# A planner's table of lengths: one flat hand-over replaced by one per engine, and new holding times

## The chip, the cores and the metric

The kernel runs on one core of one Trainium2 chip. The metric is the device time of one execution in microseconds. Before the change the median of three runs is 3795.69 us (3791.31 to 3797.09).

## What is computed

The input x is 8 images of 128 channels and 32 x 32 positions, so 1024 tokens of 128 channels for each image. Three layers follow each other, each with 8 heads of 16 channels:

```
conv: xn = group_norm(x);  w = softmax(q.k / 4) over all 1024 keys;  x = (x + proj(w.v)) / sqrt(2)
attn: t = layer_norm(t);   causal softmax(q.k / 4);                  t = t + proj(ctx)
ffn:  t = layer_norm(t);   t' = t + depthwise_conv3(t);  logits = q.k * 128**-0.5
      idx = top 16 of 1024 logits of each query; softmax over those 16 alone; t = t + wo(out)
```

There are 3 x 8 x 8 = 192 heads, each with a score matrix of 1024 x 1024. In an ffn head the 16 largest scores of each row have to be found before the softmax.

## The kernel before, in words

Each head is 8 steps of 128 keys or queries. Its scores are made twice. TensorE makes a score tile of 128 queries by up to 1024 keys in one of two PSUM buffers ("tile", L1174; in attn heads only the causal part, with a mask added in L1177). VectorE reads it: for conv and attn heads one row maximum ("max", L1092, width 128 x (u + 1) in attn), for ffn heads four passes: "a" finds the 8 largest (L1096), "b" drops them (L1103, it reads the score buffer for the last time and frees it), "c" finds the next 8 (L1107), "d" drops these (L1111). "b" of a tile waits until ScalarE has read the result of the tile two places earlier. ScalarE then makes a mask from the result of "d" ("mask", L952), and GpSimd negates the maxima ("negate", L876 to L882); TensorE transposes these ("max_rows", L1183) and ScalarE copies them into the stacked queries ("maxrow", L957).

Later TensorE makes the scores again, transposed, in blocks of 128 keys by 512 queries ("block", L1200; ffn heads add four matmuls with the mask, L1206, and their first block waits for all 8 masks of the head; attn heads add a causal mask, L1203). Two such blocks alternate in PSUM: a block waits for the exponential of two blocks earlier. ScalarE takes the exponential ("exps", L947), TensorE multiplies it with the values ("values", L1219). At the end of a head come "head_done", "turn", "rows_out", "invert" and "normalise". Around the heads of an image lie a prologue (group norm or layer norm, with "centre", "variance" of 16 small matmuls in L1253, "scale", then the projections of q, k and v) and an epilogue (transposes, the output projection, the residual). They all use one PSUM bank, "side", which each user must wait to see emptied.

The heads run in the order 14 conv, 8 attn, 8 conv, then mixes of one ffn, one or two attn and one conv head (the constant `ORDER`), so selection passes, which only ffn heads have, begin after the first 30 heads and the last heads are ffn alone. The program of each engine is written out in full, and each engine runs its own list in order; semaphores join them.

Those lists come from a planner that runs in Python when the kernel is built, `merge()`. Each engine has several streams of jobs (the blocks, the tiles of ffn heads, the other tiles, the passes a to d in one fixed sequence, the row maxima, the epilogues and so on), each sorted by due step. The planner keeps a clock for each engine. For the head of each stream it works out when it could start: when the engine is free, when its needs are done (`NEEDS`, `FREES`, `needs`), and, on "side", when the bank is emptied. On each engine the job with the smallest sum of start and 0.05 times due step (`EAGER`) is its candidate, and the engine whose candidate starts first gets it. The length of a job is in `LASTS`, or in `length` where it depends on the kind of head. A need counts as met 0.06 us after the job that meets it has ended (`start`); DMA jobs end later by `LATE`. The same pass hands out the two score buffers. A block is due at its step plus 0.1 (`ITEMS`), a tile at the time that `fill_buffers` gives it from the planned sequence of passes.

In the trace's example below, step 441 is the second step of the ffn head number 55; its third block is due at 441.1, and the second tile of the next ffn head, number 58, at 439.59.

```
        for k in needs(name, of, u, n):
            if k not in done:
                return None
            t = max(t, done[k] + 0.06)
        return t
...
                    if t is not None:
                        score = (t + EAGER * item[0], t)
```

Of the kernel before, what the change touches and what calls it, by code (L numbers as in the profile page):

```python
# [14 lines left out]
TILES = T // P  # L15
# [343 lines left out]
for _b in HEAD:  # L359
# [26 lines left out]
    + [(16 * (i - 1), "load", i, 0, 0) for i in range(1, IMAGES)],  # L386
}
LASTS = {
    "block": 0.22, "tile": 0.44, "values": 0.46, "turn": 0.4, "max_rows": 0.5, "transpose_mix": 1.0, "project": 0.9,
    "centre": 0.9, "variance": 0.4, "scale": 0.9, "group": 0.1, "project_q": 0.9, "project_k": 0.9, "project_v": 1.1,  # L390
    "exps": 0.57, "mask": 1.06, "copy": 1.06, "head_done": 0.4, "rows_out": 0.3, "maxrow": 1.02, "mix_out": 0.6,
    "residual": 0.65, "group_out": 1.2, "centred_out": 1.2, "variance_out": 0.2, "scale_out": 0.6, "convolve_own": 3.4,
    "q_out": 0.65, "k_out": 0.65, "v_out": 0.6, "q_upper": 1.06, "k_upper": 1.06, "q_middle": 1.06, "k_middle": 1.06,
    "a": 1.22, "b": 1.29, "c": 1.22, "d": 1.29, "fold": 0.9, "channel_moments": 1.9, "group_variance": 0.5, "group_scale": 0.5,
    "invert": 1.65, "normalise": 0.45, "negate": 1.3, "halve": 2.6, "residual_added": 1.27, "convolve_others": 4.3,
    "variance_eps": 0.2, "rsqrt": 1.65, "gn_rsqrt": 0.6, "diagonals": 1.9, "rescale": 1.27, "q_rest": 2.13, "q_lower": 2.13,
    "k_rest": 2.13, "k_lower": 2.13, "fetch": 0.12, "store_q": 0.2, "store_k": 0.2, "store": 0.1, "load": 0.1,
}
LATE = {"fetch": 3.2, "store_q": 4.0, "store_k": 4.0, "load": 3.0, "store": 3.0}

NEEDS = {
# [33 lines left out]
def merge():  # L435

    streams = {}
    for engine, items in ITEMS.items():
        for item in items + STEPS[engine]:
            at, name, of, u, n = item  # L440
# [15 lines left out]
    free = dict.fromkeys(lists, 0.0)  # L456
    done, order = {}, {e: [] for e in lists}
    buffers, buffer_of, out = [("start", None), ("start", None)], {}, {}
    prologue_order = sorted(PROLOGUES.values(), key=lambda c: c.order)
    emptied = [None]  # L460
    done["start"] = 0.0

    def key(name, of, u, n=0):
        if name == "block" or name == "exps":
            return name, of.g, u, n
        if isinstance(of, Chain):
            return name, of.kind, of.image, u or 0
        return name, of.g if isinstance(of, Head) else of, u
# [95 lines left out]

    def length(name, of, u, n):
        if name == "block":
            return 0.22 if of.kind == "conv" else 0.44 if of.kind == "ffn" else 0.26 - 0.05 * (u % 4) * (n == 0)
        if name == "exps":
            return 0.57 if of.kind != "attn" or (u < 4 and n) else 0.2 + 0.09 * (4 - u % 4)
        if name == "tile":  # L570
            return 0.45 if of.kind != "attn" else 0.15 + 0.05 * u
        if name == "values":
            return 0.54 if of.kind != "attn" else 0.14 + 0.04 * (TILES - u)
        if name == "max":
            return 1.15 if of.kind == "conv" else 0.08 + 0.143 * (u + 1)
        return LASTS[name]

    def start(engine, item):
        at, name, of, u, n = item
        t = free[engine]  # L580
        if name in EMPTIED_BY and emptied[0] is not None:
            if emptied[0] not in done:
                return None
            t = max(t, done[emptied[0]] + 0.06)
        for k in needs(name, of, u, n):
            if k not in done:
                return None
            t = max(t, done[k] + 0.06)
        return t

    left = sum(len(v) for lists_ in lists.values() for v in lists_)
# [1 line left out]
    while left:  # L593
        best = None
        for e in lists:
            for i, stream in enumerate(lists[e]):
                if place[e][i] < len(stream):
                    item = stream[place[e][i]]
                    t = start(e, item)
                    if t is not None:  # L600
                        score = (t + EAGER * item[0], t)
                        if e not in choice or score < choice[e][0]:
                            choice[e] = (score, i, item, t)
        assert choice, [(e, lists[e][i][place[e][i]][1:2]) for e in lists for i in range(len(lists[e])) if place[e][i] < len(lists[e][i])]
        e = min(choice, key=lambda e: choice[e][3])
        _, i, item, t = choice[e]
        choice.clear()
        at, name, of, u, n = item
        place[e][i] += 1
        left -= 1  # L610
        free[e] = t + length(name, of, u, n)
        k = key(name, of, u, n)
        done[k] = free[e] + LATE.get(name, 0.0)
        order[e].append(item[1:])
        if name in EMPTIED_BY:
            emptied[0] = key(EMPTIED_BY[name], of, u)
        if name == "tile":
            b = min((done.get(k, 1e9), i) for i, (k, _) in enumerate(buffers))[1]
            out[of.g, u] = (b, buffers[b][1])
            user = "b" if of.kind == "ffn" else "copy" if (of.g, u) in COPY_NUMBER else "max"  # L620
            buffers[b] = (key(user, of, u), (of, u))
    return order, out, free


ORDERS, BUFFER, _ = merge()
TENSOR_ORDER, SCALAR_ORDER, VECTOR_ORDER, POOL_ORDER, SYNC_ORDER = (ORDERS[e] for e in ("pe", "act", "dve", "pool", "sp"))

# [724 lines left out]
```

## Time and profile before

| | us |
|---|---|
| median of three runs | 3795.69 |
| lowest, highest | 3791.31, 3797.09 |
| the profiled execution | 3789.72 |
| its span | 3787.8 |
| VectorE busy | 3378.5 (89%) |
| TensorE busy | 3179.5 (84%) |
| ScalarE busy | 2587.2 (68%) |
| GpSimd busy | 905.2 (24%) |

The span goes from the first to the last instruction of the one profiled execution; 1.9 us of that execution lie outside it. In the profile PE is TensorE's matmuls, PEld its weight loads, DVE VectorE, ACT ScalarE, POOL GpSimd, SP SyncE. Matmuls are pipelined and their ends are modelled, so a busy TensorE is not TensorE at its peak. VectorE's next instruction may start a little before the last one's record ends, so its holding time is read from start to start. Idle time in brackets is the time that the engine was idle before an instruction, and behind the arrow stands what ended it.

### The profile page before, as it was taken

The numbers are of one execution on the slowest core, as the hardware profiler recorded it, in microseconds if no ns is written. First come the engines' busy times: TensorE is split into PE (matmuls) and PEld (weight loads), VectorE is DVE, ScalarE is ACT, GpSimd is POOL, SyncE is SP. The second block draws the span as 40 slices with busy tenths as digits, with TensorE's granted clock in tenths as the row PEclk, the third lists the DMA queues.
The fourth block names the chain that finished last, engine by engine and source line by source line (L and its number), as shares of the span: only waits on it lengthen the run. The fifth ranks groups of instructions, "written<-read, shape, count | busy, mean of one in ns | idle before, by whom it ended". The sixth has DMA issues, their size and how long they took to land. (4 is left out here: it accounts for less than half of the span.)

```text
span 3787.8 us, 67730 instructions
## 1 busy us (share of the span) xinstructions
PE 3179.5 (84%) x26260; PEld 1367.0 (36%) x26260; DVE 3378.5 (89%) x4183; ACT 2587.2 (68%) x4385; POOL 905.2 (24%) x1198
## 2 busy tenths in 40 slices
PE   6999988998898888988889988888888777776564
PEld 2334333443344333433334433443334333332222
DVE  5756699999999999999999899999999899989996
ACT  4887776886677866777667766677667665565454
POOL 1242421431123311232113321133112321121001
PEclk9999999998899998999989989998889887767676
DMA  4121130210001210111001111011000110010000
GB/s 141 43 97 35 42 103 24 93 59 22 27 18 59 88 32 22 55 55 55 27 22 59 55 52 32 18 59 55 28 23 21 47 56 26 9 51 19 5 1 6
DMA packets 76302, 165.00 MB, mean 44 GB/s; under 512 B 8912, under 2 KB 9168, under 8 KB 75984
## 3 DMA queue, kind: packets, MB, share of 16 engines
q1 hardware_dynamic: 75264, 159.42, 12.5%
q8 instruction: 210, 3.44, 0.4%
q10 hardware_dynamic: 720, 1.25, 0.1%
q14 instruction: 108, 0.88, 0.1%
HBM read 80.94 MB, written 79.69 MB: 42 GB/s over the span
## 5 line engine op out<-in xcount | busy, mean ns | idle before, releaser
L947 ACT ACTIVATE p_exp<-score_t 128x512 f32<-128x512 f32 (+3 forms) x2816 | 1510.0, 569 | 518.5 <-PE score_t L1206 314.1
L1200 PE MATMUL score_t<-qstack,kstack 98*128 98x512 bf16 (+3 forms) x2816 | 1052.3, 392 | 163.5 <-issue 87.6
L1092 DVE TENSOR_REDUCE rowmax<-score 128x1 f32<-128x1024 f32 (+7 forms) x1024 | 1000.5, 980 | 203.3 <-PE score L1174 130.1
L1174 PE MATMUL score<-kstack,qstack 96*128 96x512 bf16 (+3 forms) x2816 | 900.3, 404 | 244.9 <-DVE picked L1103 146.3
L1219 PE MATMUL o_acc<-p_exp,v 128*17 128x256 f32 (+3 forms) x12288 | 862.4, 359 | 11.9 <-ACT p_exp L947 8.6
L1096 DVE MAX8 best<-score 128x8 f32<-128x1024 f32 x512 | 627.3, 1225 | 108.3 <-PE score L1174 107.0
L952 ACT ACTIVATE unpicked<-picked 128x1024 bf16<-128x1024 f32 x512 | 538.6, 1053 | 239.7 <-DVE picked L1111 238.7
L852 POOL TENSOR_TENSOR inv_sum<-rows,neg_one 128x8 f32<-128x8 f32 x192 | 318.4, 1658 | 1570.8 <-ACT rows L970 1570.8
L1107 DVE MAX8 next_best<-picked 128x8 f32<-128x1024 f32 x512 | 622.3, 1215 | 0.0
L1103 DVE MATCH_REPLACE8 picked<-best,score 128x1024 f32<-128x1024 f32 x512 | 621.5, 1214 | 0.3 <-issue 0.3
L1111 DVE MATCH_REPLACE8 picked<-next_best,picked 128x1024 f32<-128x1024 f32 x512 | 618.5, 1208 | 0.0
L1200 PEld LDWEIGHTS score_t<-qstack,kstack 98*128 98x128 bf16 x2816 | 277.6, 100 | 748.5 <-ACT p_exp L947 391.6
L1174 PEld LDWEIGHTS score<-kstack,qstack 96*128 96x128 bf16 x2816 | 230.9, 102 | 600.3 <-issue 288.1
L1206 PE MATMUL score_t<-cb,unpicked 128*128 128x128 bf16 x4096 | 436.8, 233 | 0.0
L1206 PEld LDWEIGHTS score_t<-cb,unpicked 128*128 128x128 bf16 x4096 | 348.2, 105 | 197.5 <-issue 69.2
L1219 PEld LDWEIGHTS o_acc<-p_exp,v 128*17 128x17 f32 x12288 | 215.5, 96 | 371.7 <-issue 243.5
L957 ACT ACTIVATE qstack<-side 2x1024 bf16<-2x1024 bf16 x192 | 195.3, 1017 | 143.5 <-PE side L1183 141.3
L1183 PE MATMUL side<-cb,negmax 128*2 128x128 bf16 x1536 | 137.6, 242 | 52.4 <-POOL negmax L882 30.2
L1183 PEld LDWEIGHTS side<-cb,negmax 128*2 128x2 bf16 x1536 | 100.2, 92 | 125.7 <-issue 69.8
L876 POOL TENSOR_SCALAR neg_top<-best 128x8 f32<-128x8 f32 x64 | 15.7, 246 | 458.3 <-DVE best L1096 458.0
L1177 PE MATMUL score<-cb 128*128 128x128 bf16 x512 | 118.7, 232 | 0.0
L1226 PE MATMUL side<-cf,head_out 128*128 128x128 f32 x384 | 79.1, 288 | 44.8 <-ACT head_out L964 38.7
(98 smaller groups left out, 2019.6 us busy)
## 6 DMA issues: line engine op xcount, KB each, us to landing
qstack<-q_rows SPq DMA_DIRECT2D x192, 192.0 KB, 2.6
kstack<-k_rows SPq DMA_DIRECT2D x192, 192.0 KB, 2.8
q_rows<-qparts SPq DMA_DIRECT2D x24, 768.0 KB, 3.5
k_rows<-kparts SPq DMA_DIRECT2D x24, 768.0 KB, 3.3
q_rows<-qparts SPq DMA_DIRECT2D x24, 512.0 KB, 4.5
k_rows<-kparts SPq DMA_DIRECT2D x24, 512.0 KB, 4.2
q_rows<-qparts SPq DMA_DIRECT2D x24, 256.0 KB, 4.6
k_rows<-kparts SPq DMA_DIRECT2D x24, 256.0 KB, 4.4
```

The costliest lines, as they stand in the source:

```text
L852: nc.gpsimd.tensor_tensor(inv_sum[:, b.g % 2, :], rows[:, b.g % 2, :, D], neg_one[:], ALU.pow).then_inc(inv_ready, 1)
L947: nc.scalar.activation(p_exp[:, s % RING, half * HALF + lo:(half + 1) * HALF], score_t[:, u % 2, lo:HALF], ACT.Exp, scale=SCALE[b.kind]).t ...
L952: nc.scalar.activation(unpicked[:, b.rank % 2, u, :], picked[:, u % 2, :], ACT.Relu, bias=1.0, scale=1e-38)\
L1092: nc.vector.reduce_max(rowmax[:, b.rank % 4, u:u + 1], flat[BUFFER[b.g, u][0]][:, 0:w], AX_X).then_inc(x_used, 1)
L1096: nc.vector.max(best[:, b.rank % 2, u, :], flat[BUFFER[b.g, u][0]]).then_inc(first_best, 1)
L1103: nc.vector.match_replace(picked[:, u % 2, :], best[:, b.rank % 2, u, :], flat[BUFFER[b.g, u][0]], REMOVED).then_inc(f_used, 1)
L1107: nc.vector.max(next_best[:, u % 2, :], picked[:, u % 2, :]).then_inc(second_best, 1)
L1111: nc.vector.match_replace(picked[:, u % 2, :], next_best[:, u % 2, :], picked[:, u % 2, :], REMOVED)\
L1174: ins = nc.tensor.matmul(dst[:, half, 0:w], q, kstack[0:ROWS, to, half * HALF:half * HALF + w], start=True, stop=not masked)
L1200: ins = nc.tensor.matmul(dst[:, lo:HALF], k, qstack[0:ROWS_M, to, half * HALF + lo:(half + 1) * HALF], start=True, stop=not (diagonal or b ...
L1206: ins = nc.tensor.matmul(dst[:, i * P:(i + 1) * P], unpicked[:, b.rank % 2, 4 * half + i, j * P:(j + 1) * P], mask_ident, start=False, sto ...
L1219: ins = nc.tensor.matmul(o_acc[c * RUN:c * RUN + D + 1, first * RUN:OW], v[:, b.n, b.image % 2, j, b.head, :], p_runs[:, s % RING, first:T ...
```

## The change

The table of lengths gets new values, the lengths that depend on the kind of head too. The flat hand-over of 0.06 us goes; in its place the end of a job counts as later by a figure that depends on the engine that ran it (`AFTER`), for DMA jobs by `LATE` as before, and both additions of 0.06 are removed. Only `merge()` uses these numbers. The due steps, the streams, `EAGER` and the functions that write the instructions stay.

```
@@ -386,16 +386,18 @@
     + [(16 * (i - 1), "load", i, 0, 0) for i in range(1, IMAGES)],
 }
 LASTS = {
-    "block": 0.22, "tile": 0.44, "values": 0.46, "turn": 0.4, "max_rows": 0.5, "transpose_mix": 1.0, "project": 0.9,
-    "centre": 0.9, "variance": 0.4, "scale": 0.9, "group": 0.1, "project_q": 0.9, "project_k": 0.9, "project_v": 1.1,
-    "exps": 0.57, "mask": 1.06, "copy": 1.06, "head_done": 0.4, "rows_out": 0.3, "maxrow": 1.02, "mix_out": 0.6,
-    "residual": 0.65, "group_out": 1.2, "centred_out": 1.2, "variance_out": 0.2, "scale_out": 0.6, "convolve_own": 3.4,
-    "q_out": 0.65, "k_out": 0.65, "v_out": 0.6, "q_upper": 1.06, "k_upper": 1.06, "q_middle": 1.06, "k_middle": 1.06,
-    "a": 1.22, "b": 1.29, "c": 1.22, "d": 1.29, "fold": 0.9, "channel_moments": 1.9, "group_variance": 0.5, "group_scale": 0.5,
-    "invert": 1.65, "normalise": 0.45, "negate": 1.3, "halve": 2.6, "residual_added": 1.27, "convolve_others": 4.3,
-    "variance_eps": 0.2, "rsqrt": 1.65, "gn_rsqrt": 0.6, "diagonals": 1.9, "rescale": 1.27, "q_rest": 2.13, "q_lower": 2.13,
-    "k_rest": 2.13, "k_lower": 2.13, "fetch": 0.12, "store_q": 0.2, "store_k": 0.2, "store": 0.1, "load": 0.1,
+    "turn": 0.29, "max_rows": 0.56, "transpose_mix": 0.51, "project": 0.98, "centre": 0.98, "variance": 1.8, "scale": 0.98,
+    "group": 0.1, "project_q": 0.95, "project_k": 0.95, "project_v": 1.02,
+    "mask": 0.95, "copy": 0.95, "head_done": 0.28, "rows_out": 0.18, "maxrow": 1.04, "mix_out": 0.49, "residual": 0.57,
+    "group_out": 1.1, "centred_out": 0.98, "variance_out": 0.15, "scale_out": 0.49, "convolve_own": 3.2, "q_out": 0.57,
+    "k_out": 0.57, "v_out": 0.49, "q_upper": 0.95, "k_upper": 0.95, "q_middle": 0.95, "k_middle": 0.95,
+    "a": 1.14, "b": 1.2, "c": 1.14, "d": 1.2, "fold": 0.9, "channel_moments": 2.0, "group_variance": 0.5, "group_scale": 0.7,
+    "invert": 1.8, "normalise": 0.37, "negate": 0.95, "halve": 2.6, "residual_added": 1.23, "convolve_others": 4.9,
+    "variance_eps": 0.33, "rsqrt": 1.75, "gn_rsqrt": 0.6, "diagonals": 1.9, "rescale": 1.24, "q_rest": 2.1, "q_lower": 2.1,
+    "k_rest": 2.1, "k_lower": 2.1, "fetch": 0.12, "store_q": 0.2, "store_k": 0.2, "store": 0.1, "load": 0.1,
 }
+
+AFTER = {"pe": 0.27, "act": 0.19, "dve": 0.18, "pool": 0.14, "sp": 0.1}
 LATE = {"fetch": 3.2, "store_q": 4.0, "store_k": 4.0, "load": 3.0, "store": 3.0}
 
 NEEDS = {
@@ -564,15 +566,15 @@
 
     def length(name, of, u, n):
         if name == "block":
-            return 0.22 if of.kind == "conv" else 0.44 if of.kind == "ffn" else 0.26 - 0.05 * (u % 4) * (n == 0)
+            return 0.25 if of.kind == "conv" else 0.48 if of.kind == "ffn" else 0.22
         if name == "exps":
-            return 0.57 if of.kind != "attn" or (u < 4 and n) else 0.2 + 0.09 * (4 - u % 4)
+            return 0.49 if of.kind != "attn" or (u < 4 and n) else 0.02 + 0.118 * (4 - u % 4)
         if name == "tile":
-            return 0.45 if of.kind != "attn" else 0.15 + 0.05 * u
+            return 0.46 if of.kind != "attn" else (0.18, 0.22, 0.26, 0.27, 0.35, 0.4, 0.44, 0.5)[u]
         if name == "values":
-            return 0.54 if of.kind != "attn" else 0.14 + 0.04 * (TILES - u)
+            return 0.58 if of.kind != "attn" else 0.06 + 0.5 * (TILES - u) / TILES
         if name == "max":
-            return 1.15 if of.kind == "conv" else 0.08 + 0.143 * (u + 1)
+            return 1.13 if of.kind == "conv" else 0.06 + 0.133 * (u + 1)
         return LASTS[name]
 
     def start(engine, item):
@@ -581,11 +583,11 @@
         if name in EMPTIED_BY and emptied[0] is not None:
             if emptied[0] not in done:
                 return None
-            t = max(t, done[emptied[0]] + 0.06)
+            t = max(t, done[emptied[0]])
         for k in needs(name, of, u, n):
             if k not in done:
                 return None
-            t = max(t, done[k] + 0.06)
+            t = max(t, done[k])
         return t
 
     left = sum(len(v) for lists_ in lists.values() for v in lists_)
@@ -610,7 +612,7 @@
         left -= 1
         free[e] = t + length(name, of, u, n)
         k = key(name, of, u, n)
-        done[k] = free[e] + LATE.get(name, 0.0)
+        done[k] = free[e] + LATE.get(name, AFTER[e])
         order[e].append(item[1:])
         if name in EMPTIED_BY:
             emptied[0] = key(EMPTIED_BY[name], of, u)
```

## Rows read from the trace of the kernel before

**Rows 1.** The page: busy time of the engines, VectorE's slices and TensorE's granted clock.
```profile
PE 3179.5 (84%) x26260; PEld 1367.0 (36%) x26260; DVE 3378.5 (89%) x4183; ACT 2587.2 (68%) x4385; POOL 905.2 (24%) x1198
...
DVE  5756699999999999999999899999999899989996
...
PEclk9999999998899998999989989998889887767676
```

**Rows 2.** Busy time by stretch: us, then PE, PEld, DVE, ACT, POOL; clock, DMA.
```profile
100.00:500.00 400.00, 391.55 (x3188) 151.13 (x3186) 264.90 (x275) 310.41 (x571) 138.06 (x178) 0.98 0.19 63
...
1000.00:2800.00 1800.00, 1579.12 (x13269) 681.70 (x13267) 1691.58 (x2101) 1297.31 (x2211) 447.90 (x598) 0.92 0.13 43
...
3200.00:3700.00 500.00, 321.40 (x2462) 140.68 (x2459) 470.81 (x602) 265.93 (x404) 66.44 (x89) 0.72 0.05 18
```

**Rows 3.** VectorE's waits from 0 to 500 us: us in total, times, longest.
```profile
DVE rowmax L1092 <- PE score L1174: 110.9, 122, 8.5
DVE rowmax L1092 <- PE score L1177: 43.0, 50, 3.1
```

**Rows 4.** VectorE's waits from 500 to 3100 us.
```profile
DVE best L1096 <- PE score L1174: 106.6, 130, 2.7
DVE rowmax L1092 <- PE score L1177: 23.5, 34, 3.6
DVE rowmax L1092 <- PE score L1174: 19.2, 33, 1.8
```

**Rows 5.** VectorE's waits from 3100 us to the end.
```profile
DVE picked L1103 <- ACT unpicked L952: 28.6, 31, 3.7
```

**Rows 6.** Groups on VectorE, 1000 to 2800 us: count, busy, mean, idle before.
```profile
L1092 DVE TENSOR_REDUCE rowmax<-score 128x1 f32<-128x1024 f32 (+7 forms) x519 | 505.2, 973 | 13.8 <-PE score L1174 10.5 <-PE score L1177 2.9
L1096 DVE MAX8 best<-score 128x8 f32<-128x1024 f32 x260 | 319.0, 1227 | 92.6 <-PE score L1174 91.7
```

**Rows 7.** Timeline around a wait: start, us, engine, line, operation [idle before].
```profile
924.86 1.21 DVE L1111 MATCH_REPLACE8 picked<-next_best,picked 128x1024 f32<-128x1024 f32 x1
...
924.93 1.03 PE L1174 MATMUL score<-kstack,qstack 96*128 96x512 bf16 x2 [1.40 <-DVE rowmax L1092]
925.98 1.22 DVE L1096 MAX8 best<-score 128x8 f32<-128x1024 f32 x1
926.10 1.06 ACT L952 ACTIVATE unpicked<-picked 128x1024 bf16<-128x1024 f32 x1 [1.35 <-DVE picked L1111]
927.12 1.21 DVE L1092 TENSOR_REDUCE rowmax<-score 128x1 f32<-128x1024 f32 x1
...
927.26 0.58 PE L1200 MATMUL score_t<-qstack,kstack 98*128 98x512 bf16 x1 [1.29 <-issue]
...
928.31 1.22 DVE L1103 MATCH_REPLACE8 picked<-best,score 128x1024 f32<-128x1024 f32 x1
...
929.01 0.61 PE L1200 MATMUL score_t<-qstack,kstack 98*128 98x512 bf16 x1
...
929.84 1.06 PE L1174 MATMUL score<-kstack,qstack 96*128 96x512 bf16 x2
...
930.94 1.23 DVE L1096 MAX8 best<-score 128x8 f32<-128x1024 f32 x1 [1.41 <-PE score L1174]
```

**Rows 8.** Two stretches around it, granted clock last but two.
```profile
921.00:931.20 10.20, 6.97 (x32) 3.16 (x32) 8.79 (x12) 4.92 (x6) 0.64 (x3) 0.50 0.01 2
931.20:979.00 47.80, 40.70 (x384) 17.96 (x383) 47.20 (x60) 35.16 (x61) 10.69 (x17) 1.00 0.11 37
```

**Rows 9.** Timeline: a tile and its pass at the upper level of the clock.
```profile
1093.57 0.60 PE L1174 MATMUL score<-kstack,qstack 96*128 96x512 bf16 x2
...
1094.20 1.23 DVE L1096 MAX8 best<-score 128x8 f32<-128x1024 f32 x1 [1.46 <-PE score L1174]
```

**Rows 10.** Timeline: a variance job and the pass behind it.
```profile
1201.18 1.92 PE L1253 MATMUL side<-cf,squared 128*128 128x2 f32 x16 [0.83 <-ACT squared L1003]
...
1206.24 1.23 DVE L1096 MAX8 best<-score 128x8 f32<-128x1024 f32 x1 [2.69 <-PE score L1174]
```

## The prediction

> **What bounds the kernel now.** I read the page first, then the busy time by stage, then VectorE's waits stage by stage, then the timeline around the costliest wait. The page shows VectorE as the busiest engine that is at its peak when it is busy, 89% of the span, and it shows two levels of it: about 5 to 7 tenths in the first five slices, 9 after that [rows 1]. The busy time by stage says why. From 100 to 500 us TensorE is busy for 391.55 of 400 us, because that stretch holds the first heads and almost no selection pass, so TensorE sets its end. From 1000 to 2800 us VectorE is busy for 1691.58 of 1800 us and TensorE for 1579.12; from 3200 us on TensorE has long pauses and VectorE still 470.81 of 500 us [rows 2]. So VectorE sets the time from 500 us on, and its idle time there is what an order can win or lose.
>
> In the first 500 us VectorE's waits for score tiles are large (110.9 and 43.0 us), but they lie beside a full TensorE and are worth nothing [rows 3]. From 500 to 3100 us VectorE waits for TensorE to fill a score buffer: 106.6 us before the first selection pass of a tile ("a", L1096) and 23.5 + 19.2 us before a row maximum (L1092), together 149.3 us [rows 4]. After 3100 us only ffn heads are left; there it waits 28.6 us for ScalarE's masks [rows 5].
>
> The middle has one odd property. There are 260 "a" passes in 1800 us [rows 6], 8 for each ffn head, so 32.5 groups of one ffn, one attn and one conv head at 55.4 us. By the old constants VectorE's share of a group is 8 x (1.22 + 1.29 + 1.22 + 1.29) for the passes, 8 x 1.15 for conv maxima and 0.64 + 0.143 x 36 for attn maxima: 55.15 us. The kernel runs at the pace that its planner assumed, although VectorE's own busy time is 1691.58 / 32.5 = 52.05 us per group. The remaining 3.3 us per group are waits that the planner did not foresee.
>
> **Where such a wait comes from.** At each change from one ffn head to the next TensorE needs the last mask. In the row example the pass "d" starts at 924.86, the mask at 926.10, and TensorE, idle for 1.29 us, starts the first block at 927.26; the third block starts at 929.01, the tile for the next "a" only behind it at 929.84, and VectorE starts "a" at 930.94 after 1.41 us idle [rows 7]. The buffer of that tile was free from the end of the maximum, 928.33 (927.12 + 1.21). I find 30 waits of this kind in the timeline, with nothing but two or three ffn blocks between the free buffer and the tile: 36.2 us together.
>
> **The change, part by part.** Nothing is added to the program: counts and sizes of instructions stay, and with the same streams as input only the order on each queue can move, SyncE's and GpSimd's included. Every cost is therefore a wait that goes or comes.
>
> *The head boundary.* I work the planner's choice, from the start of "d" as 0. Old constants: mask ready 1.29 + 0.06, done 2.41, first block 2.47, its exponential from 2.97 to 3.54, third block possible at 3.60. The buffer is free after d, a and a maximum, 1.29 + 1.22 + 1.15 + 0.06 = 3.72. The choice goes by start plus 0.05 times the due step, 441.1 for the block and 439.59 for the tile, so the tile has 0.08 in its favour; the block leads by 0.12 and wins by 0.04. New constants: mask 1.20 + 0.18, done 2.33, first block 2.52, exponential from 3.27 to 3.76, third block at 3.95; buffer free at 1.20 + 1.14 + 1.13 + 0.18 = 3.65. Now the tile wins by 0.38. So it moves in front of the third block, if VectorE's order around it stays. In the trace that is 929.84 - 929.01 = 0.83 us earlier for each boundary [rows 7], 30 x 0.83 = 25 us. What is late next: the third block and its exponential, which have slack as ScalarE is the less busy engine [rows 1]. Bounds: 0 if VectorE's order moves too, 36 us if the whole wait goes.
>
> *The clock at this place.* The granted clock is 0.50 from 921.0 to 931.2 us, that is 1.2 GHz, after TensorE had stood idle twice for over a microsecond; from 931.2 on it is 1.00 [rows 8, 7]. A tile takes 1.10 us from its start to VectorE's start at the lower level (929.84 to 930.94) and 0.63 us at the upper (1093.57 to 1094.20) [rows 7, 9]. Both plans give it one number, 0.51 before (0.45 + 0.06) and 0.73 after. With the upper level the wait would vanish, 30 x 1.21 = 36 us; with the lower one 0.58 us of it stays, and the sum is the 25 us. I take 25, as the idle time before the first block stays in the new order too. The Trainium skill ("TensorE: Matmul & The Clock Gate", Part 1: The HAM clock gate) says that the slow clock is the default and that only activity lifts it; by that rule, too, the boundary stays at the slow level, and a plan with one length per job must be too optimistic there.
>
> *Layer norm's variance.* Its 16 matmuls hold TensorE for 1.92 us [rows 10]; the old plan says 0.40, the new 1.80. Eleven of VectorE's waits have a variance job between the free buffer and the tile, 13.7 us together, the longest 2.69 us [rows 10]. With the right length the planner can see the tile coming late and give VectorE another maximum first. I take 10 us, bounds 0 and 13.7.
>
> *The other waits for tiles.* 149.3 - 36.2 - 13.7 = 99.4 us in short waits. The plan's error for a tile goes from 0.12 too short to 0.10 too long at the full clock, and from 0.59 to 0.37 too short at half [rows 7, 9]; VectorE's passes go from 0.08 too long (1.22 against 1.14 from 925.98 to 927.12) to right. I take a third, 33 us, as I expect new waits when VectorE asks for tiles some 3% sooner while TensorE, 88% busy in the middle [rows 2], has the same work. Bounds 0 and 99.
>
> *What I cost at nothing.* The first 500 us: TensorE's work covers every wait there; were it not so, its own idle time, 8 us, is the bound [rows 2]. The last 600 us: one stream of passes in a fixed sequence, so the order can't move except ScalarE's masks among its exponentials; 0, bounds 28.6 us either way [rows 5]. Transfers: SyncE's costs are the same and its lists keep their sequence; a fetch moves only as its head's blocks move.
>
> Sum: 25 + 10 + 33 = 68 us. The profiled execution took 3789.7 us around a span of 3787.8 and lies 6.0 us under the median of the runs shown, 3795.7. So 3722 against the profile, and 3728 us as a median.
>
> **The rivals.**
> *The errors only change sign, no difference.* The new numbers are no better in size for several hand-overs: tile to pass 0.73 against 0.63, "d" to mask 1.38 against 1.24 measured [rows 7, 9]. A plan that believes in late tiles can put jobs ahead of them that then make them late. Against it: VectorE's passes, its largest cost, become right, and a plan that is too long leaves room, where one that is too short leaves waits. Time 3795.7, within 0.2% (7.6 us, about what a measurement of this kernel can tell from no change). Chance 0.10.
>
> *Mask waits take the place, slower.* "b" waits for the mask of two tiles earlier (L1103). Its place today is the end, 31 waits of 0.92 us each [rows 5]; in the middle there are hardly any. The new plan lets a VectorE pass finish sooner and a mask start later (hand-over 0.18 instead of 0.06), so ScalarE may get exponentials ahead of masks, and "b" stands with every later pass and maximum behind it. With two such waits in each of some 47 groups, 94 x 0.92 = 87 us come in; with only the first two terms won, 35 us, the result is +52 us: 3848. It decides from 38 waits on. For it: ScalarE is in order and 68% busy. Against it: the new mask, 0.95, is shorter than the old 1.06. Chance 0.16.
>
> *Nearly all waits go.* If a right plan feeds VectorE as the old plan believed it did, 130 of the 149.3 us go: 3666. It needs TensorE at full clock at the boundaries, and the row shows 0.50 there [rows 8]. Chance 0.11.
>
> **How the numbers follow.** My forecast has 0.63; its own range is 3690 to 3780. Faster by over 0.2% is forecast and last rival, 0.74; same 0.10; slower 0.16. The range of 8 in 10 goes down to 3680, which leaves out most of the last rival, and up to 3815, which takes in the case of no change and the milder part of the slower one, with the loss of 28.6 us at the end.
>
> **What would show it.** Right: VectorE's waits for score tiles between 500 and 3100 us fall from 149 to near 80 us; at the boundary the tile stands ahead of the third block and the wait is near 0.6 us; groups come every 54 us instead of 55.4. Busy times of all engines stay, except TensorE's, which follows its clock. Wrong: more waits of "b" for masks in the middle, or the same sum of tile waits in other places, or a stage before 500 us that grew.

## The result

The changed kernel takes 3634.5 us (median of four runs, 3633.3 to 3635.3) against 3796.1 us before: a ratio of 0.958, 95% interval 0.956 to 0.959. That is 161.6 us faster. I had forecast 68 us and a range down to 3680 us, so the sign was right and the time lies below the range.

The page of the changed kernel shows the same work (compare [rows 1]): VectorE's slices after the first five are all at 9 now but the last, TensorE's clock is a little higher, and the busy times hardly move, except TensorE's, which falls by 78 us.

```profile
PE 3101.4 (85%) x26260; PEld 1353.7 (37%) x26260; DVE 3362.3 (93%) x4183; ACT 2572.8 (71%) x4385; POOL 903.3 (25%) x1198
...
DVE  5756699999999999999999999999999999999996
...
PEclk9999999998989998999999999899999888777676
```

Where the time went is read from ScalarE's copy at the end of a head ("head_done"), once for head number 29 (counted from 0), the last ahead of the first ffn head, and once for head number 173, an attn head near the end. First the kernel before, then the changed one (timeline, start and duration):

```profile
506.46 0.38 ACT L964 ACTIVATE head_out<-o_acc 128x256 f32<-128x256 f32 x1 [3.54 <-PE o_acc L1219]
...
3167.05 0.38 ACT L964 ACTIVATE head_out<-o_acc 128x256 f32<-128x256 f32 x1
```

```profile
497.96 0.38 ACT L966 ACTIVATE head_out<-o_acc 128x256 f32<-128x256 f32 x1
...
3046.51 0.38 ACT L966 ACTIVATE head_out<-o_acc 128x256 f32<-128x256 f32 x1 [0.37 <-PE o_acc L1221]
```

With spans of 3787.8 and 3633.1 us the three stages are 506.5, 2660.6 and 620.7 us before, and 498.0, 2548.6 and 586.6 us after: 8.5, 112.0 and 34.2 us gained, 154.7 together. (The profiled execution of before was faster than the median; that is most of the difference to 161.6.) The busy times of the middle stage, in the columns of [rows 2], before and after:

```profile
506.46:3167.05 2660.59, 2323.56 (x19733) 1018.13 (x19731) 2501.22 (x3130) 1911.80 (x3262) 667.47 (x882) 0.92 0.13 44
```

```profile
497.96:3046.51 2548.55, 2256.73 (x19718) 1005.00 (x19716) 2487.70 (x3126) 1892.38 (x3255) 664.65 (x882) 0.94 0.14 46
```

VectorE is busy there for 13.5 us less and idle for 98.5 us less. VectorE's waits of the changed kernel in the middle and, in the last line, at the end (us in total, times, longest):

```profile
DVE rowmax L1094 <- PE score L1176: 29.3, 31, 1.3
DVE best L1098 <- PE score L1176: 18.9, 36, 1.7
DVE rowmax L1094 <- PE score L1179: 8.2, 13, 1.5
DVE picked L1105 <- ACT unpicked L954: 1.5, 3, 0.6
...
DVE picked L1105 <- ACT unpicked L954: 1.9, 3, 1.0
```

The waits for tiles in the middle are 56.4 us where [rows 4] had 149.3, those for masks at the end 1.9 where [rows 5] had 28.6. Groups come every 52.7 us (273 "a" passes in the 1800 us of [rows 6], so 34.1 groups) instead of 55.4:

```profile
L1098 DVE MAX8 best<-score 128x8 f32<-128x1024 f32 x273 | 334.1, 1224 | 14.1 <-PE score L1176 13.7
```

The head boundary of [rows 7], same heads, in the changed kernel:

```profile
896.28 0.58 PE L1202 MATMUL score_t<-qstack,kstack 98*128 98x512 bf16 x1 [1.29 <-issue]
...
897.09 0.63 PE L1202 MATMUL score_t<-qstack,kstack 98*128 98x512 bf16 x1
...
897.94 1.06 PE L1176 MATMUL score<-kstack,qstack 96*128 96x512 bf16 x2
...
898.79 0.63 PE L1202 MATMUL score_t<-qstack,kstack 98*128 98x512 bf16 x1
...
899.04 1.23 DVE L1098 MAX8 best<-score 128x8 f32<-128x1024 f32 x1 [0.48 <-PE score L1176]
...
899.65 0.63 PE L1202 MATMUL score_t<-qstack,kstack 98*128 98x512 bf16 x1
...
900.50 1.06 PE L1176 MATMUL score<-kstack,qstack 96*128 96x512 bf16 x2
...
901.60 1.23 DVE L1094 TENSOR_REDUCE rowmax<-score 128x1 f32<-128x1024 f32 x1 [1.33 <-PE score L1176]
```

The tile now stands ahead of the third block, and "a" waits 0.48 us (I had 0.58). But the next tile is behind that block and a fourth, and the maximum waits 1.33 us, where before it followed "a" without a gap. The two waits are 1.81 us together in place of 1.41: here nothing was won. It was won at places such as the sixth tile of ffn head 73, first before, then after (timeline):

```profile
1230.25 1.22 DVE L1103 MATCH_REPLACE8 picked<-best,score 128x1024 f32<-128x1024 f32 x1
...
1231.44 0.65 PE L1219 MATMUL o_acc<-p_exp,v 128*17 128x160 f32 x8
...
1232.03 0.39 PE L1200 MATMUL score_t<-qstack,kstack 98*128 98x256 bf16 x1
...
1232.46 0.63 PE L1219 MATMUL o_acc<-p_exp,v 128*17 128x128 f32 x8
1233.02 0.29 PE L1200 MATMUL score_t<-qstack,kstack 98*128 98x128 bf16 x1
...
1233.35 0.52 PE L1219 MATMUL o_acc<-p_exp,v 128*17 128x96 f32 x8
1233.80 1.35 PE L1174 MATMUL score<-kstack,qstack 96*128 96x512 bf16 x3
1234.88 1.23 DVE L1096 MAX8 best<-score 128x8 f32<-128x1024 f32 x1 [1.89 <-PE score L1174]
```

```profile
1189.22 1.22 DVE L1105 MATCH_REPLACE8 picked<-best,score 128x1024 f32<-128x1024 f32 x1
...
1190.49 0.11 PEld L1176 LDWEIGHTS score<-kstack,qstack 96*128 96x128 bf16 x2 [0.47 <-DVE picked L1105]
1190.49 0.77 PE L1176 MATMUL score<-kstack,qstack 96*128 96x512 bf16 x3
...
1191.88 1.22 DVE L1098 MAX8 best<-score 128x8 f32<-128x1024 f32 x1
```

"b" frees the buffer at 1231.47 before; TensorE has just begun a product with the values, makes two blocks and two more products, and the tile starts 2.3 us late. After, the tile is the next job, TensorE stands ready for it, and it starts 0.05 us after "b" ends (1190.44).

### The profile page after: what moved, and what is told of

Its sections match the earlier page's. It is cut to its first block, busy times and chain, and to the rows that moved or that the text cites. A ratio compares the mean times of both kernels' runs of the same rounds, so it can differ in the third digit from the quotient of the medians.

```text
span 3633.1 us, 67730 instructions
## 1 busy us (share of the span) xinstructions
PE 3101.4 (85%) x26260; PEld 1353.7 (37%) x26260; DVE 3362.3 (93%) x4183; ACT 2572.8 (71%) x4385; POOL 903.3 (25%) x1198
## 4 chain that ended last, share of the span: by engine, by line
DVE 56%; PE 29%; issue 10%; ACT 3%; DMA 1%; POOL 0%; SPq 0%; POOLq 0%; ACTq 0%; DVEq 0%
DVE picked L1105 13%; DVE picked L1113 12%; DVE best L1098 11%; DVE rowmax L1094 10%; DVE next_best L1109 10%; PE score L1176 7%; PE score_t L1202 7%; PE o_acc L1221 6%; PE score_t L1208 3%; ACT p_exp L949 1%; PE side L1282 1%; PE side L1287 1%; PE side L1294 1%; PE side L1185 1%; PE side L1262 1%
## 5 line engine op out<-in xcount | busy, mean ns | idle before, releaser
L1176 PE MATMUL score<-kstack,qstack 96*128 96x512 bf16 (+3 forms) x2816 | 886.4, 396 | 257.8 <-DVE rowmax L1094 139.4
L1176 PEld LDWEIGHTS score<-kstack,qstack 96*128 96x128 bf16 x2816 | 214.4, 101 | 639.2 <-DVE rowmax L1094 258.9
L878 POOL TENSOR_SCALAR neg_top<-rowmax 128x8 f32<-128x8 f32 x128 | 30.5, 238 | 380.3 <-DVE rowmax L1094 379.2
L1205 PE MATMUL score_t<-cb 128*128 128x128 bf16 x512 | 113.7, 222 | 0.0
```

Source lines behind the costliest of these rows:

```text
L1176: ins = nc.tensor.matmul(dst[:, half, 0:w], q, kstack[0:ROWS, to, half * HALF:half * HALF + w], start=True, stop=not masked)
```

## The experiments

Most are one execution beside one of the kernel before on the same chip; executions of the kernel before lay between 3780.7 and 3800.0 us, so a single ratio is good to some 0.3%. The changed kernel's ratio is 0.958.

| | us | before, same chip | ratio |
|---|---|---|---|
| hand-overs alone | 3701.6 | 3792.8 | 0.976 |
| lengths alone | 3694.8 | 3792.8 | 0.974 |
| VectorE's lengths alone | 3685.5 | 3792.8 | 0.972 |
| shaken lengths | 3784.7 | 3792.8 | 0.998 |
| changed, VectorE's lengths old | 3690.2 | 3800.0 | 0.971 |
| VectorE's lengths and hand-overs | 3643.1 | 3800.0 | 0.959 |
| TensorE's hand-over alone | 3719.9 | 3800.0 | 0.979 |
| tile and third block swapped | 3795.2 | 3800.0 | 0.999 |
| changed, variance 0.40 | 3644.7 | 3787.8 | 0.962 |
| changed, VectorE 7% too fast | 3625.1 | 3787.8 | 0.957 |
| before, tiles favoured | 3736.0 | 3787.8 | 0.986 |
| changed, tighter hand-overs | 3639.0 | 3787.8 | 0.961 |
| before with filler | 3766.2 | 3800.0 | 0.991 |
| changed with filler | 3623.7 | 3800.0 | 0.954 |
| before, VectorE 7% too fast | 3679.8 | 3800.0 | 0.968 |
| VectorE 7% too fast, tiles favoured | 3600.3 | 3800.0 | 0.947 |

**Which part: hand-overs or lengths?** The table of lengths of before with the new hand-overs; the new lengths with the old hand-over; VectorE's lengths alone; and a reshuffle that keeps the errors:

```
e1   LASTS, length() of before;  done[k] = free[e] + LATE.get(name, AFTER[e])
e2   AFTER = {"pe": 0.06, "act": 0.06, "dve": 0.06, "pool": 0.06, "sp": 0.06}
e3   before, with "a": 1.14, "b": 1.2, "c": 1.14, "d": 1.2 and max 1.13 / 0.06 + 0.133 * (u + 1)
e4   before, with length * (0.99 + 0.002 * (sum(map(ord, name)) % 11))
```

> The hand-overs per engine alone, over the holding times of before. Theory H (the planner lacked the 0.1 to 0.2 us until a result is seen, so it put jobs that looked ready ahead of tiles): most of the 161 us, 3650 to 3700 us, VectorE's waits for tiles between 500 and 3100 us well under 100 us instead of 149. Theory L (the lengths did it, above all VectorE's passes planned 7% too long, which gave TensorE room for other jobs ahead of tiles): at most 40 us gained, 3755 or more, and groups of one ffn, attn and conv head still come every 55 us. Theory S (any new numbers reshuffle the order): anywhere from 3700 to 3830 us with no pattern.

> The new holding times alone, hand-over left at a flat 0.06 us. Theory H: at most 40 us gained, 3755 us or more, and the third ffn block still ahead of the tile at the head boundary. Theory L: most of the gain, 3640 to 3690 us, groups every 53 us. If both parts are needed: about half, near 3715 us. Theory S: no pattern.

> Only VectorE's four passes and its row maxima get the new lengths (1.14, 1.20, 1.13), all else as before. Theory L in its narrow form (VectorE's pace alone): as good as all new lengths, within 20 us of that run. Theory H: 3780 to 3810 us, no gain, or a loss, since tiles are then planned even tighter against a VectorE that is planned faster.

> The kernel before with every planned length shaken by up to 1% up or down by job name: as wrong as before, another order. Theory S: moves by 30 us or more. Theories H and L: within 15 us of 3796, so that the size of a chance reshuffle is known.

Hand-overs gave 91 us, all lengths 98, VectorE's lengths alone 107, the reshuffle 8. Neither theory H nor L holds by itself; each part alone is worth more than half. Theory S is less surely out: the reshuffle was a small one. In TensorE's list, as the planner writes it, another job than before stands at 600 of 6600 places, with the changed kernel's numbers at 5007. (VectorE's own list hardly moves with these, at 143 of 3096 places.) What speaks against chance is the direction: every other run with a changed plan, here and below, gained some 50 us or more. A reshuffle as large as the change but without its direction was not run. VectorE's waits in the middle with its lengths alone:

```profile
DVE best L1096 <- PE score L1174: 33.4, 38, 2.3
DVE rowmax L1092 <- PE score L1174: 24.5, 37, 1.3
DVE rowmax L1092 <- PE score L1177: 17.3, 31, 2.3
```

75.2 us instead of 149.3, from the new lengths of five kinds of job. All lengths together were no better than these.

**Two causes, or all numbers?**

```
e5   changed, with "a": 1.22, "b": 1.29, "c": 1.22, "d": 1.29 and max 1.15 / 0.08 + 0.143 * (u + 1)
e6   e1 and e3 together
e7   e1 with AFTER = {"pe": 0.27, "act": 0.06, "dve": 0.06, "pool": 0.06, "sp": 0.06}
e8   changed, with "variance": 0.4
```

> The changed kernel with VectorE's pass and maximum lengths put back to the old, 7% too long ones; hand-overs and all other new lengths stay. Theory D (two causes: VectorE's lengths and the hand-overs; the other lengths do nothing): like the hand-overs alone, 3690 to 3715 us. Theory A (all new lengths matter, TensorE's and ScalarE's as well): clearly between, 3650 to 3680 us.

> The kernel before with hand-overs per engine and VectorE's lengths alone; TensorE's, ScalarE's and GpSimd's lengths stay old, with variance still planned at 0.40 us. Theory D: as good as the whole change, 3625 to 3645 us. Theory A: 3655 us or more, and VectorE waits of over 2 us behind variance jobs.

> The kernel before with only TensorE's hand-over raised, 0.06 to 0.27; the other engines' stay 0.06 and all lengths old. If the late tile and block are what the planner lacked, most of the 91 us of all hand-overs: 3700 to 3725 us. If ScalarE's and VectorE's hand-overs (exponential to block, d to mask) matter as much: 3745 to 3780 us.

> The changed kernel with the variance job planned at 0.40 us again instead of 1.80. My second term: 10 us lost, 3640 to 3650 us, with VectorE waits over 2 us behind variance jobs. If the term is empty, as the hand-overs and VectorE's lengths alone (which kept 0.40) nearly suggest: 3628 to 3640 us.

Theory D held: without VectorE's lengths 3690, at the lower end of what D said, and with hand-overs and VectorE's lengths alone 3643, within 10 us of the whole. TensorE's hand-over alone gave 80 of the 91 us. The variance length cost 10 us when put back, as I had taken it, though its ratio leaves anything from 6 to 29 us; VectorE's waits for tiles in its middle are 64.5 us (35.3, 17.4 and 11.8) where the changed kernel has 56.4, but none is over 1.6 us, where I had expected over 2. VectorE's waits for tiles in e6's middle are 61.0 us (27.9, 19.1 and 14.0), close to the changed kernel's 56.4.

**My head boundary by itself.**

```
e9   before, and after merge():
     for i, (one, two) in enumerate(zip(pe, pe[1:])):
         if one is ("block", ffn head, 1, 0) and two is a tile: pe[i:i + 2] = [two, one]
```

> The order of before, with one thing changed by hand: at each head boundary where the third ffn block stands right in front of a tile, the two change places (30 places more have the tile first, 46 of 47 in the middle). My first term alone: 25 us, 3760 to 3775 us, VectorE's waits for tiles 149 to some 120 us. If the moved block only makes the next tile late: 3785 us or more. If this boundary is what the whole gain hangs on: 3720 us or less.

4.7 us, less than the scatter. The waits in the middle say why:

```profile
DVE best L1099 <- PE score L1177: 86.6, 136, 2.1
DVE rowmax L1095 <- PE score L1177: 36.9, 51, 1.3
DVE rowmax L1095 <- PE score L1180: 24.9, 39, 1.7
```

"a" waits 20.0 us less than in [rows 4] and the maxima 19.1 us more (61.8 against 42.7): the block that gave way makes the next tile late.

**Right numbers, or only early tiles?**

```
e12  changed, with "a": 1.06, "b": 1.12, "c": 1.06, "d": 1.12 and max 1.05 / 0.06 + 0.123 * (u + 1)
e14  before, with the lengths of e12
e13  before, with score = (t + EAGER * item[0] - (0.2 if item[1] == "tile" else 0.0), t)
e10  changed, with AFTER "pe": 0.17, "dve": 0.12
```

> The changed kernel with VectorE planned faster than it is: passes 1.06 and 1.12, maxima 1.05 and 0.06 + 0.123 a step (about 7% too short, as the old ones were 7% too long). Theory X (right lengths matter): loses about as much as the old lengths did with these hand-overs, 3675 to 3700 us. Theory P (what matters is that the plan makes TensorE fill tiles early; a VectorE planned faster only asks for them sooner): 3610 to 3645 us.

> The kernel before with all its old numbers, only the planner's choice favours a score tile by 0.2 us over other jobs. Theory P: half or more of the gain, 3680 to 3720 us, without any number being right. Theory X: under 40 us, 3760 us or more, since the plan still believes that VectorE has no idle time and sees no late tile.

> The changed kernel with the hand-overs that I read from the trace at full clock, 0.17 for TensorE instead of 0.27 and 0.12 for VectorE instead of 0.18. Theory X: as good or better, 3615 to 3640 us. If the longer hand-over of TensorE stands in for its stretches at half clock, where a tile takes 1.10 us to reach VectorE: worse, 3650 to 3670 us.

> The kernel before with VectorE planned 7% too fast (1.06, 1.12, 1.05) and all else old, hand-overs flat at 0.06. Theory P (a plan that believes in a faster VectorE gives tiles their place ahead of other jobs): as the right lengths alone or better, 3650 to 3690 us. Theory X (right lengths matter): clearly worse than the right lengths alone, 3720 us or more.

VectorE planned 7% too fast is as good as VectorE planned right (0.957 against 0.958, and 0.968 against 0.972 without the hand-overs), while 7% too slow costs 56 us (e5). So at this size it is the sign of the error that counts, theory P and not X. Favouring tiles with all the old numbers gave 52 us, between the two theories, short of the half that P expected and more than X allowed: the waits for tiles fell to 85.9 us in the middle, but those of "b" for masks rose there and stayed at the end. The middle, then the end, of that kernel:

```profile
DVE rowmax L1092 <- PE score L1174: 38.3, 45, 1.4
DVE best L1096 <- PE score L1174: 28.4, 40, 3.2
DVE picked L1103 <- ACT unpicked L952: 21.1, 25, 3.4
DVE rowmax L1092 <- PE score L1177: 19.2, 24, 2.5
...
DVE picked L1103 <- ACT unpicked L952: 28.5, 20, 3.7
```

The tighter hand-overs made no difference that one execution can tell, so 0.27 for TensorE is not seen to do more than the 0.17 read at full clock.

**The clock.** Four matmuls, whose result is overwritten, before each ffn head's first block:

```
     ...
     if j == 0 and n == 0:
         if b.kind == "ffn":
             pe.wait_ge(exp_done, b.exps - 1)
             for _ in range(4):
                 nc.tensor.matmul(score_t[:, b.exps % 2, :], kstack[0:ROWS, to, 0:P],
                                  qstack[0:ROWS, to, 0:HALF], start=True, stop=True)
         pe.wait_ge(maxrow_out, b.g + 1)
     ...
```

> The kernel before, with four extra 512-column matmuls (their result is overwritten) on TensorE right before the first block of each ffn head, where it stands idle for over a microsecond; they wait for nothing that the block doesn't wait for. Theory C (the half clock at these places is a cause of the waits): the granted clock rises, VectorE's waits for tiles fall, 3740 to 3775 us. Theory N (the clock follows the order, and is not what costs): no gain or a loss, 3785 to 3830 us, as the extra work itself stands ahead of tiles.

> The changed kernel with the same filler. Theory C: 3600 to 3625 us, as the 38 us of waits left at the head boundaries shrink. Theory N: 3630 to 3670 us.

On the kernel before it gained 34 us beside the execution on its chip, 30 against the median. First the stretch of the kernel before, then that with filler (columns as [rows 2], the clock is the last but two):

```profile
500.00:3160.00 2660.00, 2322.72 (x19696) 1017.52 (x19693) 2499.31 (x3128) 1907.87 (x3251) 666.06 (x883) 0.92 0.13 44
```

```profile
500.00:3140.00 2640.00, 2341.57 (x19958) 1027.56 (x19959) 2501.95 (x3136) 1911.71 (x3264) 666.80 (x885) 0.94 0.13 44
```

Extra work on TensorE made the kernel faster, and the granted clock rose from 0.92 to 0.94. The changed kernel has 0.94 in its middle without a filler. VectorE's waits for tiles in the middle fell from 149.3 to 124.6 us (93.4, 23.7 and 7.5). Sorted by the granted clock just ahead of each wait's end, those at half clock fell from some 75 to some 25 us, and those at full clock rose from some 75 to some 100. So theory C fits, the half clock is a cause of part of the waits; that the filler acts through the clock alone was not separated. At the boundary of [rows 7] it did not shorten the wait (timeline of the kernel before with filler):

```profile
922.54 0.63 PE L1204 MATMUL score_t<-qstack,kstack 98*128 98x512 bf16 x1
...
924.96 0.38 PE L1204 MATMUL score_t<-qstack,kstack 98*128 98x512 bf16 x1
925.16 1.23 DVE L1096 MAX8 best<-score 128x8 f32<-128x1024 f32 x1 [1.41 <-PE score L1174]
```

The second block's matmul takes 0.63 us as at the lower level, "a" still waits 1.41 us, and the block behind its tile, at 924.96, is the first whose matmul is down to 0.38 us. That activity lifts the slow clock is what the Trainium skill says ("TensorE: Matmul & The Clock Gate", Part 1: The HAM clock gate); the two granted clocks agree. With the changed kernel the filler's 11 us are near the scatter; its waits for tiles in the middle are 44.4 us in place of 56.4.

**A version that beats both.** VectorE 7% too fast (e12) and tiles favoured (e13's line), once, then over several runs, and with the filler:

> The changed kernel with VectorE planned 7% too fast and score tiles favoured by 0.2 us in the choice. If tile priority adds: 3600 to 3620 us. If the faster VectorE already gives tiles all the place that helps: 3620 to 3640 us, or worse where other jobs now come late.

> The same kernel as the run with VectorE planned 7% too fast and tiles favoured by 0.2 us, over several rounds: 3595 to 3605 us, ratio to before near 0.948.

> That kernel with the filler of four matmuls before each ffn head's first block. Theory C: another 5 to 15 us, 3585 to 3595 us. If the favoured tiles already stand where the filler helps: no difference or up to 10 us lost, 3600 to 3610 us, since only 10 us of waits are left at the boundaries.

3605.6 us (3598.6 to 3606.7), ratio to before 0.950, interval 0.949 to 0.952, so about 0.8% below the changed kernel's. With the filler 3607.0 us, ratio 0.951, interval 0.950 to 0.953: no difference, and theory C's further 5 to 15 us are not there where few waits are left. The waits for tiles in the middle of the version without filler are 26.9 us:

```profile
DVE best L1098 <- PE score L1176: 15.6, 22, 2.3
DVE rowmax L1094 <- PE score L1179: 9.3, 10, 3.9
...
DVE rowmax L1094 <- PE score L1176: 2.0, 6, 0.5
```

## Why the prediction was wrong

The bound and the direction held, and so did the main place of the loss: VectorE's waits for tiles in the middle, made by a plan with wrong lengths. The sum put all 68 us there and nothing elsewhere; the three stages gave 8.5, 112.0 and 34.2 us. Two of its terms failed above all: the last 600 us, taken as nothing, and the other waits for tiles, of which only a third was to go. Term by term:

- *The head boundary, 25 us.* The order changed as worked out, and in the example the first wait fell a little further than forecast. Its worth did not hold: alone it is 4.7 us, since the displaced block delays the next tile. I had named the third block as late next and given it slack on ScalarE; what was late was the tile behind it.
- *The variance job, 10 us.* Put back, it cost 10 us, with a wide margin, and 8 us of waits for tiles in the middle.
- *The other waits, 33 us of 99.* This step failed. All waits for tiles in the middle fell by 92.9 us, from 149.3 to 56.4, where my three terms had 68. With the first two terms as forecast that leaves 58 us for this one, and at their upper bounds (36.2 and 13.7) still 43. (The middle's 112.0 us also hold the 13.5 us by which VectorE's busy time fell, for which I had no term.) I had let new waits eat two thirds of them because TensorE was 88% busy. It had the room; its idle time in front of a tile whose buffer VectorE still held grew from 106.1 us (72.5 and 33.6) to 146.3 us (117.8 and 28.5): the tile is more often the next job in its queue. These four numbers are from TensorE's waits, first before, then after:

```profile
PE score L1174 <- DVE rowmax L1092: 72.5, 90, 2.9
...
PE score L1174 <- DVE picked L1103: 33.6, 45, 2.9
```

```profile
PE score L1176 <- DVE rowmax L1094: 117.8, 139, 2.9
...
PE score L1176 <- DVE picked L1105: 28.5, 39, 2.2
```

- *The last 600 us, nothing.* The other step that failed: they gave 34.2 us. I bounded them by the 28.6 us of mask waits and took 0, as the passes there have one sequence. The masks among ScalarE's exponentials, which I named as the exception and gave no price, were 26.7 us of it (28.6 to 1.9). VectorE's busy time behind the mark fell by another 5.7 us (555.63 to 549.91), a part of it work that now stands ahead of the mark (711 and 708 instructions). The mask waits of the end fall with the same two causes: they are 15.7 us with TensorE's hand-over alone, 9.4 with VectorE's lengths alone, 1.7 with all hand-overs and VectorE's lengths. Nor were only ffn heads left from 3100 us on, as I wrote: the last row maximum before starts at 3266.68.
- *The first 500 us, nothing.* 8.5 us, about the 8 us that I gave as its bound.
- *The clock.* I assumed one level at the boundaries in either order, and that was so there; elsewhere in the middle the clock rose, and I had no term for that. The two pauses of [rows 7] that I named for its fall, 1.40 and 1.29 us, lie inside the slow stretch; the two ahead of it are 1.11 us (to 917.34) and 1.21 us (to 920.44).
- *The rivals.* The time is nearest to the one in which nearly all waits go, to which I gave 0.11, and below it; but 92.9 us of tile waits went, not its 130, and the example's boundary stayed at half clock, so it is near by its number and not by its account. The mask waits went the other way. The errors did change sign for the hand-overs, and it was no loss: that a plan too long leaves room stood in that rival as the argument against it, and I did not use it for the size.

A signal was in the text: a kernel that keeps its planner's pace to half a per cent, with 3.3 us of waits in each group. It called for a larger share than a third, and for a range that reaches the whole of these waits. But the planned pace is no limit: with the new hand-overs alone VectorE's planned 55.15 us for each group stay as they were, and groups came every 54.1 us (266 "a" passes in the 1800 us of [rows 6]). Why TensorE's longer hand-over pulls tiles forward was not taken apart. A likely way is that later exponentials make later blocks, so that the planner finds tiles first; that is argued, not shown.

## What to carry to other kernels

In an order planned ahead, compare the pace of the planned bottleneck with its own busy time: where the kernel keeps the planned pace and the engine could go faster, suspect the plan, and give every stage in which that engine waits a price, the last one too. In this kernel planning the bottleneck engine too slow by 7% cost 56 us, too fast by 7% nothing, so in doubt try short lengths for it; and the hand-over from its feeder must not be too short (0.27 us for 0.06 gave 80 us; beside the new lengths 0.17 did as well as 0.27, as far as one execution tells). A job moved forward is worth only what the job that it displaces does not make late, which the waits of the next two consumers show.

## What the runs showed of the hardware

VectorE's busy time fell by 16.2 us (3378.5 to 3362.3) with the same instructions. An instruction that need not wait starts some 0.08 us before the record of the last one ends (in [rows 7] "a" starts at 925.98, and "d" before it ends at 924.86 + 1.21 = 926.07), so each wait that goes also gives this overlap back. With some 165 fewer waits of over 0.15 us that makes about 13 of the 16.2 us, an estimate. And an engine that stands idle at the wrong place can be worth filling: some 24 to 34 us, by the execution that it is set beside, came from matmuls whose result is never used.
